# A two-layer graph attention kernel: the node table keeps h alone, and W1 W2 is applied to layer 2's means

## The edit

- A table row is 65 words (h and g). z of a node is no longer copied to the table: VectorE adds it to x straight from PSUM, with three pairs of PSUM banks instead of two, and the rows are stored as soon as h is there (`h_normed`, not `z_out`).
- The node stage interleaves the halves of a turn on ScalarE and TensorE, holds ten x turns instead of eight, and the first sixteen stores of x[dst] are issued ahead of its loop, during the count.
- Layer 1's means are of h; h of the destinations comes back through an identity product instead of W1 W2 and the bias product.
- In layer 2 sources' and destinations' means are turned (8 products of 128x128), multiplied by W1 W2 for the logits (2 products 512 wide), and the mean of a turn is turned again (4) and multiplied by W1 W2 with the constant row added (4 and one bf16). Where identity products added z before (12 of 128x128), none is left. The products with `we` and `attr` stay. Its turns are pipelined by hand: turn k's mean is taken in the next round, its output row two rounds later. The destinations' tiles are four deep.
- The last seam is followed by one more transpose and product.

```diff
-R = 2 * D + 1
+R = D + 1
-XN = 8
+XN = 10
...
             def save_nodes(k):
...
-                sp.wait_ge(s["z_out"], k + 1)
+                sp.wait_ge(s["h_normed"], 2 * k + 2)
...
             for k in range(XN):
                 load_dense(k)
+            for k in range(RX):
+                save_fetched(k)
             for k in range(U + 3):
...
-                if k < U:
+                if RX <= k < U:
                     save_fetched(k)
...
             def out_dense(k):
-                r = k % TN
-                dve.wait_ge(s["z_out"], k + 1)
                 for b in range(2):
+                    dve.wait_ge(s["z_made"], 2 * k + b + 1)
                     rows_ = XD[:, k % XN, b * T:(b + 1) * T, :]
-                    last = dve.tensor_tensor(rows_, rows_, TD[:, r, b, :, D:2 * D], ALU.add)
+                    last = dve.tensor_tensor(rows_, rows_, pz3[k % 3][b].rearrange("p (t d) -> p t d", d=D), ALU.add)
...
-            def z_nodes_out(k):
-                r = k % TN
-                act.wait_ge(s["z_made"], k + 1)
...
-                act.activation(TD[:, r, :, :, D:2 * D], pz[:, :, :].rearrange("p b (t d) -> p b t d", d=D),
-                               ACT.Copy).then_inc(s["z_out"], 1)
...
             for k in range(U):
-                norm_nodes(k)
+                norm_nodes(k, 0)
                 if k >= 1:
-                    z_nodes_out(k - 1)
-                node_rows_out(k)
-            z_nodes_out(U - 1)
+                    node_rows_out(k - 1, 1)
+                norm_nodes(k, 1)
+                node_rows_out(k, 0)
+            node_rows_out(U - 1, 1)
...
-            def z_dst(k, r):
+            def rows_dst(k, r):
+
                 if known(k, 2):
                     pe.wait_ge(s["agg_step"], (k - 1) * AG_STEPS)
                 for j in range(T // 2):
-                    pe.matmul(pY[:, r, j * P:(j + 1) * P], hts[:, r, 1, j * P:(j + 1) * P], w12[:, :],
-                              start=(j == 0), stop=True, skip_group_check=True)
-                last = pe.matmul(pY[:, r, :], ones_h[:, :], cb3[:, :], start=False, stop=True, skip_group_check=True)
-                last.then_inc(s["zd_made"], 1)
+                    last = pe.matmul(pY[:, r, j * P:(j + 1) * P], hts[:, r, 1, j * P:(j + 1) * P], ident[:, :],
+                                     start=True, stop=True)
+                last.then_inc(s["hd_back"], 1)
```

## The program it belongs to

```python
def _gatv2(x, src, dst, eattr, W, b, We, att, bias, n_nodes):
    xl = x @ W + b
    m = _leaky(xl[src] + xl[dst] + eattr @ We)
    logits = m @ att
    mx = segment_max(logits, dst)
    e = exp(logits - mx[dst])
    alpha = e / segment_sum(e, dst)[dst]
    return segment_sum(xl[src] * alpha[:, None], dst) + bias

# src, dst are followed by one loop edge per node; a loop's features are the mean
# of the features of the node's incoming edges
h = maximum(layernorm(x), 0)
h1 = _gatv2(h, src_a, dst_a, ea_a, W1, b1, We1, att1, bias1, n)
out = x + _gatv2(h1, src_a, dst_a, ea_a, W2, b2, We2, att2, bias2, n)
```

## Baseline

| | |
|---|---|
| time, median of 3 | 2270.7 us (2269.31 to 2271.05) |
| the profiled execution | 2271.62 us, span 2269.9 us |
| busy PE / DVE / ACT / POOL | 1435.4 / 1434.4 / 1013.7 / 1625.8 us |
| DMA | 328.30 MB, mean 145 GB/s |
| chain that ended last | POOL 54%, issue 18%, DVE 10%, DMA 8%, ACT 4% |

### One profiled run, no edit

One profiled execution on the slowest core, in us unless ns is written; L12 is line 12 of the kernel. 1 busy time (PEld: TensorE's weight loads), 2 busy tenths in 40 slices (PEclk: granted clock), 3 DMA queues, 4 the chain that ended last, 5 costly groups with the idle time before them and its releaser, 6 DMA issues.

```text
span 2269.9 us, 37469 instructions
## 1 busy us (share of the span) xinstructions
PE 1435.4 (63%) x10009; PEld 1133.7 (50%) x10009; DVE 1434.4 (63%) x5032; ACT 1013.7 (45%) x2562; POOL 1625.8 (72%) x1606
## 2 busy tenths in 40 slices
PE   4994676676669999999960004534454454488882
PEld 2442555555546666666640004534454454488882
DVE  7998677666648888888886885323333333355564
ACT  4773988888956666766730001111111111122220
POOL 7772677777067777777736777777777777777777
PEclk9997978888889999999985556766666666677775
DMA  6110788989755656656634664222222222233331
GB/s 222 25 26 10 261 290 296 314 305 305 274 185 170 178 166 178 175 167 178 175 103 133 177 177 127 63 59 78 70 68 78 68 70 78 65 105 111 111 95 52
DMA packets 187166, 328.30 MB, mean 145 GB/s; under 512 B 42289, under 2 KB 60497, under 8 KB 186916
## 3 DMA queue, kind: packets, MB, share of 16 engines
q1 hardware_dynamic: 136214, 264.02, 33.7%
q0 software_dynamic: 50560, 62.84, 12.8%
q10 hardware_dynamic: 270, 0.00, 0.0%
HBM read 155.85 MB, written 180.03 MB: 148 GB/s over the span
## 4 chain that ended last, share of the span: by engine, by line
POOL 54%; issue 18%; DVE 10%; DMA 8%; ACT 4%; SPq 3%; PE 1%; DVEq 1%; POOLq 0%
POOL RING L538 36%; POOL out L542 18%; DMA out<-BIG 6%; DVE RING L835 4%; ACT BIG L1365 3%; DMA BIG<-in_x 2%; SPq L360 2%; DVE stats L911 1%; DVEq L835 1%; DVE stats L900 1%; POOLq L542 0%; SPq L397 0%; SPq L368 0%; DVE BIG L985 0%; ACT BIG L1378 0%
## 5 line engine op out<-in xcount | busy, mean ns | idle before, releaser
L538 POOL DMA_INDIRECT RING<-table,src_i x392 | 400.7, 1022 | 182.4 <-issue 119.2
L538 POOL DMA_INDIRECT RING<-in_x,dsti x392 | 389.2, 993 | 171.3 <-issue 121.5
L542 POOL DMA_INDIRECT out<-BIG,sca_i x392 | 410.6, 1047 | 119.4 <-issue 119.4
L538 POOL DMA_INDIRECT RING<-table,zi x392 | 408.5, 1042 | 119.5 <-issue 119.5
L1750 PE MATMUL pW<-ident,RING 128*128 128x128 f32 x392 | 122.1, 411 | 515.7 <-issue 515.7
L1750 PEld LDWEIGHTS pW<-ident,RING 128*128 128x128 f32 x392 | 98.0, 307 | 518.1 <-issue 518.1
L1413 ACT ACTIVATE BIG<-pW,zb 128x512 f32<-128x512 f32 x98 | 67.3, 687 | 539.7 <-PE pW L1752 513.8
L1365 ACT ACTIVATE BIG<-BIG,nmr,rstd 128x64 f32<-128x64 f32 x784 | 264.9, 430 | 66.8 <-DVE nmd L975 66.8
L1323 DVE TENSOR_TENSOR BIG<-BIG 128x512 f32<-128x512 f32 x49 | 33.9, 692 | 358.5 <-DMA out<-BIG,sca_i 357.7
L1536 PE MATMUL pT<-ident,BIG 128*64 128x128 f32 x1568 | 131.5, 321 | 133.2 <-ACT BIG L1365 133.0
L1536 PEld LDWEIGHTS pT<-ident,BIG 128*64 128x64 f32 x1568 | 103.2, 160 | 165.2 <-ACT BIG L1365 141.2
(11 more groups left out here) (327 smaller groups left out, 3503.5 us busy)
## 6 DMA issues: line engine op xcount, KB each, us to landing
table<-BIG SPq DMA_DIRECT2D x97, 516.0 KB
BIG<-xd_all SPq DMA_DIRECT2D x98, 256.0 KB
st_all<-ST SPq DMA_DIRECT2D x98, 256.0 KB, 2.1
BIG<-in_x SPq DMA_DIRECT2D x97, 256.0 KB
out<-BIG SPq DMA_DIRECT2D x97, 256.0 KB
xd_all<-RING SPq DMA_DIRECT2D x49, 256.0 KB, 5.3
el_all<-EL SPq DMA_DIRECT2D x49, 256.0 KB
table<-BIG SPq DMA_DIRECT2D x49, 256.0 KB
```

The source lines that it names most:

```text
L538: pool.indirect_dma_start(out=to, out_offset=None, in_=rows_of, in_offset=bass.IndirectOffsetOnAxis(ap=index, axis=0)).then_inc(signal, 16)
L542: pool.indirect_dma_start(out=rows_of, out_offset=bass.IndirectOffsetOnAxis(ap=index, axis=0), in_=frm, in_offset=None, bounds_check=limit ...
```

## On the chip

Change in run time: -2.5%.

| | before | after |
|---|---|---|
| median of 4 executions | 2270.0 us (2266.83 to 2271.05) | 2212.0 us (2205.09 to 2217.59) |
| ratio to before | 1 | 0.9745, 95% interval 0.9713 to 0.9778 |
| span of the profiled execution | 2269.9 us | 2213.5 us |
| x[dst] gathers in the node stage, first and last start | 207.7, 568.6 | 210.6, 542.6 |
| first gather of the table | 634.1 | 573.1 |

The account below looks back on a forecast made before the run. Bound by different things in turn: DMA engines, ScalarE and GpSimd's gathers in the node stage, GpSimd's row transfers in both layers. 2270.7 - 61 (node stage) + 6 (layer 2 and seam) = 2216 us, range 2195 to 2246.

Parts of the forecast that it names:

- 97 us of transfers are removed because the DMA engines bind the stage: Node stage: 25.6 MB of table rows removed and 4.2 MB of stores moved into the count, 97 us at 308 GB/s.
- afterwards the x[dst] gathers set the end, near 548, and the table is complete 25 us later: End of node stage: gathers finish near 548, last normalisation and store take 25 us, table complete near 573 instead of 634.
- GpSimd's wait for a store, 20.1 us, goes: Node stage: GpSimd's x[dst] gathers lose their 20.1 us wait for a store and so finish near 548.
- ScalarE loses 50 us: Node stage: ScalarE no longer copies z, 1.0 us per turn, 50 us in all.
- layer 1 changes nothing: Layer 1: keeps its 392 gathers; TensorE loses one bf16 product a turn, off the path: 0 us.
- layer 2's larger work on TensorE costs 5 us in its last 26 turns, the seam 1 us: Layer 2: TensorE turns grow from 9.6 to 12 to 14 us, +5 us in all; the longer end of the seam, +1.
- The way to the other side: Layer 2: clock near 0.5, TensorE turns of 17 us, last 26 lose about 5 us each, about 2320 us; slower 0.04.

## Afterwards

### Why the prediction was right in the sum and wrong in some of its reasons

Forecast were 2216 us (2195 to 2246) and faster; measured were 2212.0 us. The whole gain lies in the node stage, whose end is the first gather of the table: 634.1 before, 573.1 after, 61.0 us. Forecast was 573. By the spans of the profiled executions, 2269.9 and 2213.5 us, the rest of the kernel gave 4.6 us of it back: layer 1 took 5.1 us longer.

**The main cause.** Two things had held the stage: the order of its work, and the bytes of the wide rows. The first is shown by a kernel with rows still 129 words wide, eight x turns and the stores of x[dst] in their old place, but with the new order: ScalarE without the copy of z, rows stored once h is there, VectorE adding from a third pair of PSUM banks and one turn later, the halves of a turn interleaved. Its stage ended at 600.3 and it took 2248.1 us against 2269.2: 33.8 us of the stage. The second is shown by narrowing the rows to 65 words, with eight turns held and the stores moved: that took the stage from 599.0 to 574.4, and the kernel from 2237.5 to 2210.8 us, 24.6 us of the stage. The stores between these two gave 1.3 us, ten turns instead of eight 1.3. Together that is 61.0. By the medians of the whole kernel the same four steps are 21.1, 26.6, 10.6 and -1.2 us. The two accounts differ, in part as layer 1 took 517 to 529 us in the one profile of each kernel; so 1.3 us isn't told from nothing, and the stores' part with wide rows (1.3 or 10.6 us) stays open. No run narrowed the rows in the order of before, so what that alone would give isn't shown.

**Step: 97 us of transfers are removed because the DMA engines bind the stage.** This is the step that failed in its size and partly in its reason. The engines were 90% busy at 304 GB/s from 310 to 590 us before, and I took that rate for the ceiling. With the same wide rows, but the new order, they ran at 326 GB/s (94% busy), and the rows' 25.6 MB were worth 24.6 us, not the 84 that 25.6 MB take at 304 GB/s. Part of that shortfall is that with narrow rows GpSimd's gathers set the end before the rest of the transfers could count. The chains of waits of the stage's second part differ too, first before, from 430 to 634 us, then the kernel with the same bytes in the new order, from 430 to 600 us:

```profile
by line: DMA out<-BIG 46.1%; SPq L360 10.2%; ACT BIG L1365 9.8%; DMA BIG<-in_x 5.3%; issue 4.5%; DVE stats L911 4.1%; SPq L368 3.1%; SPq L397 2.8%; DMA table<-BIG 2.0%; ACT BIG L1378 1.8%; PE pW L1623 1.6%; DVE BIG L985 1.6%; DVE stats L900
```

```profile
by line: DMA BIG<-in_x 29.5%; DVE stats L924 22.0%; DMA out<-BIG 15.8%; ACT BIG L1400 8.3%; issue 5.9%; DVE BIG L997 3.6%; DMA table<-BIG 2.4%; SPq L403 2.1%; SPq L366 1.8%; ACT htd L1408 1.5%; DVE lnb L947 1.2%; PE pZ L1666 1.2%; PE pT L15
```

The stores of `out` and the loads of x behind them form a loop through eight buffers: the code loads x into a buffer when an old turn's sum has been stored from it, and before the change that sum came after ScalarE's copy of z. I read the first chain as this loop: a transfer on it counts with its latency as well as its bytes. That is an argument, as a chain through full queues could look alike. The sum came out right since I didn't subtract the 97 us, but asked what would bind next.

**Step: afterwards the x[dst] gathers set the end, near 548, and the table is complete 25 us later.** The path is right, and the time by luck: the gathers ended at 542.6 and the table's gather began 30.5 us later, and the two misses cancel. The path is shown by moving the gathers: with two more x[dst] buffers, 16 gathers went into the count, and the stage ended 21.0 us earlier (the kernel took 2186.9 us). Delaying them works as well: with the sixteen stores back in the loop GpSimd waited 11.2 us more and the stage ended 11.5 us later (2219.3 us).

**Step: GpSimd's wait for a store, 20.1 us, goes.** Right: 0.3 us were left. But in the stage this counts only with narrow rows. With wide ones the stores in either place made 1.3 us of difference there.

**Step: ScalarE loses 50 us.** It lost the copies, 49.6 us, and from 200 us to the end of the node stage its busy time fell from 361.2 to 313.1 us. Over the whole run it rose from 1013.7 to 1022.7 us, since layer 2 now has two new copies of 128x512 a turn on ScalarE (29.3 us each over the layer), which the prediction left out; they cost nothing that shows. Put back with narrow rows, the copies of z cost 6.9 us of the stage and 5.2 us in all: ScalarE comes second behind GpSimd, near a tie. What of the 33.8 us above belongs to the copy, what to the earlier store of the rows and what to the interleaving and the later addition stays open. The attempt to undo copy, early store and wide rows at once, keeping the interleaving, ended in a loop of its own (2348.3 us) and doesn't answer it.

**Step: layer 1 changes nothing.** Its 392 gathers took 523.9 us instead of 518.8. In the other kernels, whose layer 1 differs from that after the change in the width of the rows alone, they took 519.9 to 528.6 us with wide rows and 516.7 to 518.9 with narrow ones. The 5 us are within what one profile of each kernel can tell.

**Step: layer 2's larger work on TensorE costs 5 us in its last 26 turns, the seam 1 us.** Neither is there: from the last fetch to the last scatter of a turn 295.1 us before and 294.4 after, then 1.3 and 1.2 us. TensorE did need more where fetches and scatters alternate. From 1500 to 1900 us, first before, then after:

```profile
1500.00:1900.00 400.00, 196.11 (x1362) 195.01 (x1361) 131.30 (x370) 63.36 (x114) 308.53 (x301) 0.66 0.24 70
```

```profile
1500.00:1900.00 400.00, 275.98 (x1354) 248.62 (x1371) 147.65 (x398) 85.14 (x150) 308.50 (x301) 0.69 0.25 73
```

That is 10.4 us a turn before and 14.7 after (a turn is sixteen transfers, 21.3 us). In the last 26 turns, where the 5 us were expected, its busy time went only from 212.2 to 229.7 us, 78% of the stretch, at a granted clock of 0.74 before and 0.81 after; the step from 9.6 to 12 or 14 us a turn did not come there. GpSimd's scatters waited 0.6 us for their rows in all, as the four output buffers keep VectorE ahead. What shrank is VectorE's wait for a free output buffer over layer 2, first before, then after:

```profile
DVE BIG L1323 <- DMA out<-BIG,sca_i: 357.7, 29, 38.5
```

```profile
DVE BIG L1345 <- DMA out<-BIG,sca_i: 159.1, 24, 20.4
```

The added work was paid from idle time. The way to the other side that the prediction gave, a clock near 0.5 in layer 2, did not come either: the granted clock was 0.83 from 2000 to 2200 us, after 0.78 before, and it stood at 0.5 only in the four slices of the page from 1107 to 1328 us, ahead of most of layer 2's products. Its figure of 2320 us doesn't follow from its terms either: 26 turns at 5 us, in place of the 5 us of the forecast, make about 2341. Of the chain of waits PE had 32% after and 1% before, though no scatter waited for TensorE: a chain that passes through four full buffers may run along either engine, and a share in it is not yet a price.

### What to carry to other kernels

- A DMA share of 90% doesn't say that bytes bind. Here a new order of work moved the same bytes at 326 instead of 304 GB/s and ended the stage 33.8 us earlier, more than the 24.6 us that 25.6 MB fewer gave on top. Look whether the transfers form a loop with the buffers (load after store after sum), and take a term of bytes over rate for an upper bound only.
- Ask at once what binds next and add up that engine's own work: here the old end of the gathers less their wait for a store, 548, was within 6 us of their new end. Then take work from there: two more buffers, filled while GpSimd would be idle, gave 21 us more of the stage and 25 us in all.
- Work added ahead of full output buffers was free here: TensorE took 80 us more in 400, and the wait for a free buffer fell from 357.7 to 159.1 us over the layer. What is left of that wait is the margin.

### What the runs showed of the hardware

Most of GpSimd's scatters and gathers take 0.94 to 0.97 us each, but some take 1.4 to 1.9. In layer 2 before, one long scatter stands where VectorE runs TENSOR_TENSORs with two operands in SBUF. Scatters of before on the chain of waits, then instructions of VectorE in the same stretch:

```profile
2191.01 0.97 POOL out L542
...
2193.56 1.15 POOL out L542
...
2195.01 1.42 POOL out L542
...
2196.73 1.08 POOL out L542
...
2198.11 0.97 POOL out L542
```

```profile
2191.09 1.08 DVE L694 TENSOR_TENSOR V<-RING,EX 128x512 f32<-128x512 f32 x1 [0.30 <-ACT EX L1400]
...
2192.70 1.22 DVE L706 TENSOR_TENSOR_SCAN ST<-RM,V 128x512 f32<-128x512 f32 x1
...
2194.53 1.11 DVE L719 TENSOR_TENSOR BIG<-ST,fin 128x512 f32<-128x512 f32 x1
2195.56 0.68 DVE L721 TENSOR_TENSOR BIG<-BIG,fin 128x512 f32<-128x512 f32 x1
2196.27 0.69 DVE L1318 TENSOR_TENSOR BIG<-BIG 128x512 f32<-128x512 f32 x1
2197.00 0.69 DVE L1323 TENSOR_TENSOR BIG<-BIG 128x512 f32<-128x512 f32 x1
```

The scatter from 2195.01 to 2196.43 lies wholly under L719, L721 and L1318 and takes 1.42 us; the one at 2198.11, with none of them beside it, takes 0.97. The Trainium skill's page "GPSIMD Engine Reference", section 1 (Specifications), says that GpSimd's SBUF interfaces are shared with VectorE and contended by its instructions with two SBUF inputs. This trace agrees on that one scatter, with 0.45 us, but not throughout: the scatter at 2191.01 ran beside L694, which has two SBUF inputs too, for 0.89 us and took 0.97, and the one at 2196.73 took 1.08 with L1318 and L1323 beside it for most of its time. No run here took these instructions away, so the link is read, not tested, and what tells the long scatters from the others stays open.
